# Pre-norm attention with an FP4 feed-forward on eight cores: centred output weights, rstd behind gate and up, eight quantisation steps, six runs

## The chip, the cores and the metric

The kernel runs on the 8 cores of one Trainium2 chip, with no traffic between them. Each core computes every eighth token (256 of 2048). A time is the device time of the slowest core, in microseconds, over one execution.

## The reference

```python
x = x + attention(layernorm(x))        # 2048 tokens, width 128, 16 heads of 8, causal, softmax with max subtracted
x = x + ffn(layernorm(x))

def attention(x):                      # q, k, v projections; num / (sum(e) + 1e-8); output weights Wo
def ffn(x):                            # inner width 352
    gate, y = fp4_linear(x, w_gate), fp4_linear(x, w_up)
    return fp4_linear(silu(gate) * y, w_down)

def fp4_linear(x, w):                  # both operands quantised in blocks of 16 along the last dimension
    return fp4_quant_dequant(x) @ fp4_quant_dequant(w).T
# fp4_quant_dequant: scale = max|block| / 6; |x/scale| rounded to 0, .5, 1, 1.5, 2, 3, 4, 6; times scale
```

## The kernel before

**Setup.** Tokens come in five blocks: "q" (the core's own 256 tokens, two tiles) and the key chunks 0 to 3 (four tiles of 128 tokens each). For each block: layernorm statistics on VectorE (L1042, L1045), rstd on GpSimd with a power of -0.5 (L858, L860), the normed tokens on VectorE (L1052), their transposes on TensorE (L1220), copied by ScalarE (L967), and the q or k projection (L1226). A projection is split into three bf16 parts whose sum is the fp32 value. ScalarE casts part 1 and part 2 (L942, L946, L952). VectorE forms the rest after part 1 (L719, L724) and part 3 (L728); for chunk 3 GpSimd does both. For q, VectorE also multiplies by the head scale, with two heads side by side (L1059). Six DMAs for each block ("spread", L814 on SP's queue, L882 on GpSimd's) lay the parts into the rows of QP and KP so that one bf16 product sums the part products. ScalarE also fills rows of ones in KP (L922), and copies the value projection (L975, L977).

**Attention.** RUNS lists (first row group, last row group, quad of heads). A row group is 32 of the core's tokens, a quad is four heads, and a segment is four row groups, 128 tokens. Each run is cut into units of one segment. For a unit, TensorE computes the scores of its rows against all their keys, a bank of 512 at a time (L1159, the causal strip added by L1164), and VectorE reduces each bank to maxima (L1024). L1031 combines them, GpSimd splits the negated maximum into three parts (L895 to L901), TensorE turns them (L1235), and ScalarE writes them into QP (L982). The scores are then computed again, transposed and with the maximum subtracted ("prob", L1180). ScalarE takes the exponential (L932), GpSimd zeroes the causal triangle (L851), and TensorE multiplies by the values ("pv", L1207) into one accumulator bank. At a run's end ScalarE copies it ("acc", L938), TensorE transposes it (L1240), and VectorE divides by the denominator (L1071 to L1077).

**Feed-forward of one segment m.** attn_T (L1244, L987), the output projection (L1247), x1 = that + x (L1085), statistics (L1089, L1091), rstd on GpSimd (L905, L907), the normed fx (L1095). quantise() works on two halves in nine dependent steps (L772 to L790). Then the transpose f_T (L1251, L989), gate and up (L1260), tanh (L959), silu times up (L1105, L1108), nine quantisation steps for each half of hg, transposes (L1267, L996), the down projection (L1275), y (L1115), and the store. Three more jobs quantise the weights, after the last maximum. Batches of idle products (L1129) stand wherever the order has "warm" steps.

**Order.** make_orders() (L433) simulates the engines with the costs in STAGES and writes one instruction order for each engine and the PSUM bank of each step. It picks the open step with the lowest rank(). BANK_SHARE limits how many banks scores and probs hold at once. Everything else is semaphore waits.

## Time and profile before

| what | us |
|---|---|
| median of 3 runs (range) | 112.58 (111.45 to 120.09) |
| profiled execution | 111.48 |
| its span on the slowest core, 6 | 109.7 |
| spans of the other cores | 107.5 to 108.9 |
| busy time on core 6: PE, VectorE, ScalarE, GpSimd | 97.3, 91.2, 70.1, 50.9 |

A busy time counts when an engine executes, whether or not the end waits for it; PE's includes the idle products (20.7). The chain of work that ended last says what the end waited for, and the table of stretches says in which stage.

### The profile page before, as it was taken

What the parts mean: (1) busy time and instruction counts of PE and PEld (TensorE: products, weight loads), DVE (VectorE), ACT (ScalarE), POOL (GpSimd) and SP (SyncE); (2) the same over time, 40 slices, a digit from 0 to 9 for tenths busy, and PEclk for the clock granted to TensorE, in tenths of its full rate; (3) what the DMA queues carried; (4) which work ended last, traced back from release to release, by engine and by line L of the source; (5) the groups of instructions that cost most, each with busy time, mean ns of one, the idle gap of its engine ahead of it and who ended that gap; (6) DMA issues with size and microseconds to landing.
All of it is one profiled execution on the core that took longest, in us unless ns stands there. A gap on an engine that the chain in (4) does not pass through costs nothing.

```text
span 109.7 us, 5480 instructions; the slowest of 8 cores (107.5 to 109.7 us)
## 1 busy us (share of the span) xinstructions
PE 97.3 (89%) x2315; PEld 76.3 (70%) x2315; DVE 91.2 (83%) x284; ACT 70.1 (64%) x160; POOL 50.9 (46%) x162
## 2 busy tenths in 40 slices
PE   2969999989978998699999999979899797929997
PEld 2958777757657774576776667868668565919896
DVE  4838999698999999999999999999957706994941
ACT  3970347937846967299998798969898773002220
POOL 7553659736968644501561144616662250209000
PEclk9999999999999999999999999999999999999999
DMA  1986085898630200000000000000000000000000
GB/s 22 256 254 197 3 215 160 254 269 215 182 106 0 54 9 6 0 6 0 6 0 6 6 0 6 6 6 6 6 0 6 6 0 0 6 0 0 6 24 24
DMA packets 4823, 6.38 MB, mean 58 GB/s; under 512 B 640, under 2 KB 3712, under 8 KB 4800
## 3 DMA queue, kind: packets, MB, share of 16 engines
q1 hardware_dynamic: 4032, 4.21, 14.1%
q0 software_dynamic: 480, 1.31, 4.2%
q10 hardware_dynamic: 288, 0.52, 2.0%
q8 instruction: 18, 0.29, 1.1%
q14 instruction: 5, 0.04, 0.1%
HBM read 1.98 MB, written 0.13 MB: 19 GB/s over the span
## 4 chain that ended last, share of the span: by engine, by line
DVE 49%; PE 35%; DMA 7%; issue 3%; ACT 3%; POOL 1%; SPq 0%; ACTq 0%
DVE part_max L1024 37%; DMA x_sb<-x_keys 7%; PE ps L1129 6%; PE ps L1207 5%; PE ps L1180 5%; PE ps L1226 4%; PE ps L1230 3%; PE ps L1260 2%; PE ps L1275 2%; DVE stats L1042 2%; PE ps L1220 1%; PE ps L1159 1%; DVE neg_max L1031 1%; ACT probs L932 1%; DVE xn L1052 1%
## 5 line engine op out<-in xcount | busy, mean ns | idle before, releaser
L932 ACT ACTIVATE probs<-ps 128x384 f32<-128x384 f32 (+6 forms) x104 | 42.8, 453 | 8.6 <-PE ps L1180 6.2
L1024 DVE TENSOR_REDUCE part_max<-ps 128x1 f32<-128x512 f32 (+2 forms) x74 | 44.2, 669 | 0.4 <-PE ps L1159 0.4
L1180 PE MATMUL ps<-QP,KP 128*32 128x256 bf16 (+11 forms) x704 | 34.8, 249 | 1.0 <-issue 0.7
L1159 PE MATMUL ps<-KP,QP 128*32 128x512 bf16 (+1 forms) x320 | 28.6, 360 | 1.1 <-DVE part_max L1024 0.6
L1207 PE MATMUL ps<-probs,V 128*9 128x128 f32 (+11 forms) x704 | 27.9, 248 | 0.6 <-POOL probs L851 0.6
L851 POOL TENSOR_SCALAR_AFFINE_SELECT probs<-probs 128x64 f32<-128x64 f32 (+1 forms) x72 | 18.6, 270 | 18.2 <-ACT probs L932 17.0
L1180 PEld LDWEIGHTS ps<-QP,KP 128*32 128x32 bf16 x704 | 18.6, 96 | 7.0 <-DVE part_max L1024 1.8
L1129 PE MATMUL ps<-ident_b 128*128 128x128 bf16 x298 | 20.7, 230 | 2.0 <-POOL ident_b L838 2.0
L1129 PEld LDWEIGHTS ps<-ident_b 128*128 128x128 bf16 x298 | 19.6, 104 | 2.7 <-POOL ident_b L838 2.0
L1207 PEld LDWEIGHTS ps<-probs,V 128*9 128x9 f32 x704 | 16.0, 90 | 3.7 <-POOL probs L851 0.9
L1159 PEld LDWEIGHTS ps<-KP,QP 128*32 128x32 bf16 x320 | 9.8, 95 | 4.3 <-DVE part_max L1024 1.2
L1164 PE MATMUL ps<-strip_mask,ident_b 128*32 128x256 bf16 x128 | 8.9, 272 | 0.0
L982 ACT CAST QP<-ps 3x512 bf16<-3x512 f32 (+1 forms) x10 | 4.9, 494 | 3.2 <-PE ps L1235 3.0
L895 POOL CAST neg_parts<-neg_max 128x4 bf16<-128x4 f32 (+1 forms) x10 | 2.3, 226 | 9.2 <-DVE neg_max L1031 9.2
L1226 PE MATMUL ps<-xn_T,wa 128*128 128x512 f32 (+1 forms) x10 | 5.1, 596 | 0.2
L1235 PE MATMUL ps<-ident_b,neg_parts 128*3 128x128 bf16 x32 | 3.4, 218 | 2.0 <-DVE part_max L1024 1.7
L860 POOL TENSOR_TENSOR rstd<-var_eps,minus_half 128x4 f32<-128x4 f32 (+1 forms) x5 | 5.0, 1002 | 0.4
L946 ACT CAST parts<-qk_rest 128x512 bf16<-128x512 f32 x5 | 3.1, 618 | 3.3 <-DVE qk_rest L719 2.3
L1230 PEld LDWEIGHTS ps<-wa,xn_T 128*128 128x128 f32 x32 | 4.2, 193 | 1.4 <-issue 1.4
L882 POOL DMA_DIRECT2D KP<-parts x8 | 4.5, 561 | 0.6 <-ACT parts L952 0.6
L1220 PE MATMUL ps<-ident,xn 128*128 128x128 f32 x18 | 3.6, 297 | 1.1 <-DVE xn L1052 1.1
L1052 DVE TENSOR_SCALAR xn<-x_sb,mean_var,rstd 128x128 f32<-128x128 f32 x16 | 4.5, 351 | 0.1
(106 smaller groups left out, 128.7 us busy)
## 6 DMA issues: line engine op xcount, KB each, us to landing
KP<-parts SPq DMA_DIRECT2D x16, 128.0 KB, 2.8
KP<-parts POOLq DMA_DIRECT2D x8, 128.0 KB, 2.9
x_sb<-x_keys SPq DMA_DIRECT2D x3, 256.0 KB, 7.7
QP<-parts SPq DMA_DIRECT2D x4, 128.0 KB, 2.6
wgu_in<-w_gate_up SPq DMA_DIRECT2D x1, 352.0 KB, 7.2
wa<-w_attn ACTq DMA_DIRECT2D x1, 256.5 KB, 4.4
x_sb<-x_keys ACTq DMA_DIRECT2D x1, 256.0 KB, 7.5
QP<-parts POOLq DMA_DIRECT2D x2, 128.0 KB, 2.8
```

Of the source, the lines that this page charges most:

```text
L851: nc.gpsimd.affine_select(out=newest, in_=newest, compare_op=ALU.is_ge, fill=0.0, base=CORES - 1, pattern=[[0, heads], [CORES, SUB]], chan ...
L860: nc.gpsimd.tensor_tensor(rstd[:, k, 0:t], var_eps[:, k, 0:t], minus_half[:, 0:t], ALU.pow).then_inc(rstd_done, 1)
L932: nc.scalar.activation(probs[:, i % P_RING, 0:n], ps[:, bank_of[step], 0:n], ACT.Exp).then_inc(prob_done, 1)
L1024: ins = nc.vector.tensor_reduce(maxima[:, slots[0]:slots[-1] + 1:slots[-1] - slots[0] or 1], pieces, AX_X, ALU.max)
L1052: nc.vector.tensor_scalar(xn[:, n, t], tokens[:, t], mean_var[:, n, t, 0:1], rstd[:, n, t:t + 1], ALU.subtract, ALU.mult).then_inc(xn_done, 1)
L1129: pe.matmul(ps[:, ACC_BANK, OWN:OWN + P], ident_b[:], ident_b[:], start=True, stop=True, skip_group_check=True)
L1159: mm = pe.matmul(ps[GROUP * h:GROUP * (h + 1), slot, col:col + w], QP[:, 2 * g + k, head, GROUP * r:GROUP * (r + 1)], KP[:, 2 * g + k, k0: ...
L1164: mm = pe.matmul(ps[GROUP * h:GROUP * (h + 1), slot, col - STRIP:col], ident_b[:, 0:GROUP], strip_mask[:], start=False, stop=True, skip_gr ...
L1180: mm = pe.matmul(tile[c:c + GROUP, k * w:(k + 1) * w], KP[:, pair, kt * P + c:kt * P + c + GROUP], QP[:, pair, :, subs.start * SUB:subs.st ...
L1207: mm = pe.matmul(ps[rows:rows + DH + 1, ACC_BANK, end - n:end], V1[:, kt, g * QUAD + h, :], probs[:, i % P_RING, h % heads * n:(h % heads ...
L1226: mm = pe.matmul(bank[:, 0:w], wq if a[0] == "q" else wk, xn_T[:, n, 0:w], start=True, stop=True)
L1230: mm = pe.matmul(bank[:, t * P:(t + 1) * P], xn_T[:, n, t * P:(t + 1) * P], wv, start=True, stop=True)
```

## The change

- The softmax weights' output projection uses `wo_c`: Wo (its own load, `w_out`) less its mean over the outputs, with that mean as column 129. The core's own x is centred too (`xq_c`). The projection's result plus `xq_c` is then the centred input of the feed-forward, with its mean as column 129 (`fx`). It is quantised as it is, and the division by the deviation comes later: tanh takes `f_half` = rstd/2 as its scale, and the last product of silu takes `f_gate` = rstd squared/2. ScalarE sums the squares (`f_var`), GpSimd makes rstd (`f_rstd`) and x1 (`f_x1`). L1089, L1091 and L1095 are gone. The last step of quantising fx waits for both, as it overwrites fx.
- Quantisation has eight steps: one integer and-or gives twice or four times the rounding base's exponent, and max is folded into the add and the subtract. Step 7, the last, of most jobs is GpSimd's.
- The three bf16 parts: TensorE adds minus the part just cast into the projection's own bank (`minus_ident_b`), so each part is one cast from PSUM. Seven of the fifteen casts are VectorE's. Head scaling moves into the weights (`wq_heads`). Chunk 0 is normed by ScalarE.
- Loads: chunks 1 to 3 wait for chunk 0, all on SP. The feed-forward weights wait for the last spread.
- RUNS has six runs, eight units instead of ten. Two diagonal strips in one bank are masked by one set of products.
- The denominator's epsilon is added by ScalarE's copy (`acc`). `norm_out` multiplies by 36 columns of the identity, where out_T transposed.
- make_orders() picks by the longest way to the end plus a bias; other costs, banks (4 and 4), patience and warm steps (44, 32, 26 where there were 64, 26, 26).

```diff
-EXPONENT = 0x7F800000
+TWO_OR_FOUR = 0x40800000
+TO_ROUND_BASE = 0x0B400000
 ROUND_BASE = 1.5 * 2.0 ** 22
...
-Q_STEPS = 9
-W_SLACK = 1.5
+Q_STEPS = 8
+W_SLACK = 1.1604
...
-RUNS = [(0, 2, 3), (0, 2, 2), (0, 4, 1), (0, 4, 0), (2, 8, 2), (2, 8, 3), (4, 8, 0), (4, 8, 1)]
+RUNS = [(0, 4, 3), (0, 4, 1), (4, 8, 3), (0, 8, 2), (0, 8, 0), (4, 8, 1)]
...
-SPLIT_ON_VEC = ("q", 0, 1, 2)
+CASTS_ON_VEC = (("q", 2), (0, 1), (0, 2), (1, 1), (2, 1), (3, 0), (3, 1))
+NORM_ON_ACT = (0,)
 WEIGHTS_BEHIND = len(UNITS) - 1
-POOL_JOBS = {"w": (8,), "wd": (), "x": (), "h": (6, 7, 8)}
...
-ACT_LOADS = (1,)
-POOL_SPREADS = (("q", 3), ("q", 5), (0, 2), (0, 3), (0, 5), (1, 1), (1, 2), (2, 2), (3, 0), (3, 1))
+POOL_JOBS = {"w": (7,), "wd": (7,), "x": (), "h": (7,), "last h": (7,)}
...
-BANK_SHARE = {"score": 3, "prob": 1}
...
+BANK_SHARE = {"score": 4, "prob": 4}
...
-RANK = {"score": 37.03, "max": -74.32, "ffn": 160.68, "weights": -1.44, "setup": (-28.54, -20.12, -5.47, -10.71, 10.58),
-        "proj_v": 177.37, "pv_lag": -112.58}
...
+BIAS = {"score": 6.0829, "max": -59.5973, "prob": 1.4093, "pv": 6.2191, "w": 51.3304, "wd": -66.0344, "weights_T":
+        23.4807, "ffn": -0.5057, "ffn_T": -1.4056, "norm": -2.0634, "setup": (-2.53, 14.7951, -2.0103, 3.7499, -8.625),
+        "proj_v": -10.4955}
...
-                choices.append((max(ready, clock[eng]) + other, rank(step), ready, step))
+                choices.append((max(ready, clock[eng]) + other, 0.0 if eng == "dma" else (1001.0 if step[1] == "start" else 1000.0) if kind == "warm" else bias(step) - to_end[step, eng], ready, step))
...
+            kind, b = step
+            part = ("proj", "part_2", "part_3").index(kind)
+            if kind == "proj":
+                eng.wait_ge(shared_filled, filled(step))
+            else:
+                eng.wait_ge(rest_filled, rest_no[step] + 1)
+            copy(parts[:, block_no(b), part], ps[:, bank_of["proj", b]]).then_inc(cast_done[kind][cast_engine(b, part)], 1)
...
+                if job[0] == "x" and i == Q_STEPS - 1:
+                    eng.wait_ge(x1_done, job[1] + 1)
+                    eng.wait_ge(f_total_done, job[1] + 1)
...
-                ins = unit.scalar_tensor_tensor(out=blocks(a), in0=blocks(data), scalar=TIE_DOWN, in1=per_block(inv),
+                ins = unit.scalar_tensor_tensor(out=blocks(a), in0=blocks(data), scalar=-TIE_DOWN, in1=per_block(inv),
                                                 op0=ALU.mult, op1=ALU.mult)
             elif i == 4:
-                ins = unit.tensor_scalar(m.bitcast(I32), a.bitcast(I32), EXPONENT, None, ALU.bitwise_and)
+                ins = unit.tensor_scalar(m.bitcast(I32), a.bitcast(I32), TWO_OR_FOUR, TO_ROUND_BASE, ALU.bitwise_and, ALU.bitwise_or)
             elif i == 5:
-                ins = unit.tensor_scalar(m, m, 1.0, ROUND_BASE, ALU.max, ALU.mult)
+                ins = unit.scalar_tensor_tensor(out=a, in0=m, scalar=ROUND_BASE, in1=a, op0=ALU.max, op1=ALU.add)
             elif i == 6:
-                ins = unit.tensor_tensor(a, a, m, ALU.add)
-            elif i == 7:
-                ins = unit.tensor_tensor(a, a, m, ALU.subtract)
...
+                    if c > 0:
+                        sp.wait_ge(x_loaded[0], 16)
                     sp.dma_start(x_sb[:, c], x_keys[c]).then_inc(x_loaded[c], 16)
...
+                elif kind == "centre":
+                    pool.wait_ge(wo_summed, 1)
+                    n = link(nc.gpsimd.tensor_scalar(wo_c[:, D:D + 1], wo_total[:], 1.0 / D, None, ALU.mult))
+                    pool.wait_ge(means_done, tiles_until("q"))
+                    for m in range(SEGS):
+                        mean = mean_var[:, block_no("q"), m, 0:1]
+                        link(nc.gpsimd.tensor_copy(xq_c[:, m, D:D + 1], mean))
+                        link(nc.gpsimd.tensor_scalar(xq_c[:, m, 0:D], x_q[:, m], mean, None, ALU.subtract))
+                    pool.wait_ge(pool_chain, n)
+                    pool.wait_ge(wo_loaded, 16)
+                    nc.gpsimd.tensor_scalar(wo_c[:, 0:D], wo_in[:], wo_c[:, D:D + 1], None, ALU.subtract).then_inc(centred, 1)
+                elif kind == "f_x1":
+                    m = a[0]
+                    wait_drained(pool, ("out_proj", m))
+                    nc.gpsimd.tensor_scalar(x1[:, m], fx[:, m, 0:D], fx[:, m, D:D + 1], None, ALU.add).then_inc(x1_done, 1)
                 elif kind == "f_rstd":
...
+                    pool.wait_ge(f_total_done, m + 1)
+                    n = link(nc.gpsimd.tensor_scalar(f_var_eps[:, one], f_total[:, one], 1.0 / D, LN_EPS, ALU.mult, ALU.add))
                     pool.wait_ge(pool_chain, n)
-                    nc.gpsimd.tensor_tensor(f_rstd[:, m:m + 1], f_var_eps[:, m:m + 1], minus_half[:, 0:1],
-                                            ALU.pow).then_inc(f_rstd_done, 1)
+                    n = link(nc.gpsimd.tensor_tensor(f_rstd[:, one], f_var_eps[:, one], minus_half[:, 0:1], ALU.pow))
+                    pool.wait_ge(pool_chain, n)
+                    n = link(nc.gpsimd.tensor_scalar(f_half[:, one], f_rstd[:, one], 0.5, None, ALU.mult))
+                    pool.wait_ge(pool_chain, n)
...
+                elif kind == "ln_norm":
+                    b = a[0]
+                    n = block_no(b)
+                    act.wait_ge(bias_done, bias_no["ln_bias", b] + 1)
+                    tokens = x_q if b == "q" else x_sb[:, b]
+                    for t in range(block_tiles(b)):
+                        nc.scalar.activation(xn[:, n, t], tokens[:, t], ACT.Identity, scale=rstd[:, n, t:t + 1],
+                                             bias=norm_bias[:, n, t:t + 1]).then_inc(xn_done["act"], 1)
...
+                    nc.scalar.activation(acc_sb[:, g, GROUP * lo:GROUP * hi], ps[:, ACC_BANK, 0:GROUP * (hi - lo)],
+                                         ACT.Identity, bias=den_eps[:]).then_inc(acc_drained, 1)
+                elif kind in ("proj", "part_2", "part_3"):
+                    cast(act, nc.scalar.copy, step)
+                elif kind == "f_var":
+                    m = a[0]
+                    wait_drained(act, ("out_proj", m))
+                    nc.scalar.activation(squares[:, m], fx[:, m, 0:D], ACT.Square,
+                                         accum_out=f_total[:, m:m + 1]).then_inc(f_total_done, 1)
...
+                    act.wait_ge(f_gate_done, m + 1)
                     nc.scalar.activation(th[:, m, half * HALF:(half + 1) * HALF], ps[:, bank, 0:HALF], ACT.Tanh,
-                                         scale=0.5).then_inc(tanh_done, 1)
+                                         scale=f_half[:, m:m + 1]).then_inc(tanh_done, 1)
...
-                    nc.vector.tensor_scalar(den[:, run, 0:n], heads[:, :, :, DH], DEN_EPS, None, ALU.add).then_inc(den_done, 1)
...
+                    nc.vector.reciprocal(rden[:, run, 0:n], out_T[:, :, :, DH]).then_inc(rden_done, 1)
                     vec.wait_ge(rden_done, out_no[step] + 1)
...
+                    nc.vector.tensor_tensor(attn[:, segs[0]:segs[-1] + 1, g], out_T[:, :, :, 0:DH],
+                                            rden[:, run, 0:n].unsqueeze(3).broadcast_to([P, n, QUAD, DH]),
+                                            ALU.mult).then_inc(shared_drained["vec"], 1)
...
+                    nc.vector.tensor_tensor(fx[:, m], ps[:, bank, 0:D + 1], xq_c[:, m], ALU.add).then_inc(shared_drained["vec"], 1)
...
+                elif kind in ("part_2", "part_3"):
+                    b, part = a[0], ("part_2", "part_3").index(kind)
+                    wait_cast(pe, b, part)
+                    pe.wait_ge(idents_ready, 2)
+                    pe.matmul(ps[:, bank_of["proj", b]], minus_ident_b[:], parts[:, block_no(b), part], start=False, stop=True,
+                              skip_group_check=True).then_inc(rest_filled, 1)
...
-                        mm = pe.matmul(bank[:, 0:D], attn_T[:, a[0]], wo, start=True, stop=True)
+                        pe.wait_ge(centred, 1)
+                        mm = pe.matmul(bank[:, 0:D + 1], attn_T[:, a[0]], wo_c[:], start=True, stop=True)
```

## Rows read from the trace of the kernel before

**Rows 1.** The page: the chain that ended last, by engine.

```profile
DVE 49%; PE 35%; DMA 7%; issue 3%; ACT 3%; POOL 1%; SPq 0%; ACTq 0%
```

**Rows 2.** Stretch, length, busy PE, PEld, DVE, ACT, POOL; clock, DMA share, GB/s.

```profile
27.40:50.00 22.60, 19.79 (x667) 14.33 (x659) 22.43 (x42) 15.71 (x44) 12.81 (x49) 1.00 0.17 44
50.00:70.20 20.20, 20.15 (x609) 14.39 (x612) 20.03 (x39) 18.00 (x44) 8.20 (x38) 1.00 0.02 4
70.20:82.20 12.00, 10.95 (x373) 8.73 (x361) 10.51 (x37) 10.58 (x26) 6.42 (x17) 1.00 0.02 4
82.20:90.35 8.15, 7.06 (x233) 5.48 (x231) 3.91 (x25) 6.41 (x16) 2.78 (x10) 1.00 0.01 4
```

**Rows 3.** Critical chain, core 6: start us, length us, what.

```profile
1.25 7.30 DMA x_sb<-x_keys
...
62.37 7.79 DVE part_max L1024 x13
```

**Rows 4.** DMA issues, core 6: tensor, queue, count, KB each, us to landing.

```profile
KP<-parts SPq DMA_DIRECT2D x16, 128.0 KB, 2.8
...
x_sb<-x_keys SPq DMA_DIRECT2D x3, 256.0 KB, 7.7
```

**Rows 5.** Timeline of setup, core 6: start us, us, engine, line, operation.

```profile
1.72 1.28 ACT L922 ACT_TABLE_LOAD   x1 [1.72 <-PEq L1333]
...
5.01 0.49 DVE L1042 BATCH_NORM_STATS2 stats<-x_q 128x6 f32<-128x128 f32 x2
...
8.57 0.87 DVE L1042 BATCH_NORM_STATS2 stats<-x_sb 128x6 f32<-128x128 f32 x4 [0.92 <-DMA x_sb<-x_keys]
...
22.55 0.40 PE L1159 MATMUL ps<-KP,QP 128*32 128x512 bf16 x4 [0.34 <-DMA KP<-parts]
```

**Rows 6.** Groups of instructions, shapes apart, core 6: count, busy us, mean ns.

```profile
L1052 DVE TENSOR_SCALAR xn<-x_sb,mean_var,rstd 128x128 f32<-128x128 f32 x16 | 4.5, 351 | 0.1
...
L728 DVE TENSOR_TENSOR parts<-qk_rest,parts 128x512 bf16<-128x512 f32 x4 | 2.7, 679 | 0.7 <-ACT parts L946 0.7
...
L719 DVE TENSOR_TENSOR qk_rest<-ps,parts 128x512 f32<-128x512 f32 x3 | 2.0, 680 | 0.2 <-ACT parts L952 0.2
...
L932 ACT ACTIVATE probs<-ps 128x64 f32<-128x64 f32 x8 | 1.8, 224 | 2.6 <-PE ps L1180 2.6
```

**Rows 7.** The same view: the other two instructions of the split that VectorE loses.

```profile
L724 DVE TENSOR_TENSOR qk_rest<-qk_rest,parts 128x512 f32<-128x512 f32 x1 | 0.7, 701 | 0.0
...
L1059 DVE TENSOR_TENSOR qk_rest<-ps,head_scale 128x512 f32<-128x512 f32 x1 | 0.7, 662 | 0.0
```

**Rows 8.** Timeline of the end, core 6: start us, us, engine, line, operation.

```profile
90.35 0.27 ACT L938 COPY acc_sb<-ps 128x128 f32<-128x128 f32 x1 [0.25 <-PE ps L1207]
...
91.27 0.16 DVE L1071 TENSOR_SCALAR den<-ps 128x4 f32<-128x4 f32 x1 [4.26 <-PE ps L1240]
...
93.32 0.29 DVE L1085 TENSOR_TENSOR x<-ps,x_q 128x128 f32<-128x128 f32 x1
...
95.80 0.35 DVE L772 TENSOR_REDUCE q_scale<-fx 128x4 f32<-128x64 f32 x2
...
96.97 0.32 DVE L784 TENSOR_SCALAR q_m<-q_m 128x64 f32<-128x64 f32 x2
...
103.25 0.24 DVE L784 TENSOR_SCALAR q_m<-q_m 128x176 f32<-128x176 f32 x1
...
104.48 0.34 DVE L790 TENSOR_TENSOR hg<-q_a,q_scale 128x176 f32<-128x176 f32 x1
...
107.45 0.29 DVE L1115 TENSOR_TENSOR y_sb<-ps,x 128x128 f32<-128x128 f32 x1 [1.93 <-PE ps L1275]
```

**Rows 9.** Busy time by stretches, core 2: columns as in rows 2.

```profile
94.00:95.00 1.00, 0.00 (x0) 0.00 (x0) 1.00 (x10) 0.00 (x0) 0.00 (x0) 1.00 0.00 0
...
96.00:98.00 2.00, 2.00 (x13) 1.94 (x13) 0.18 (x2) 0.27 (x1) 1.90 (x4) 0.50 0.00 0
```

**Rows 10.** Timeline of VectorE after the last maximum, core 6.

```profile
82.39 0.29 DVE L1085 TENSOR_TENSOR x<-ps,x_q 128x128 f32<-128x128 f32 x1 [1.30 <-PE ps L1247]
```

467 lines of the change are left out of this document (239 added, 228 removed).

## The prediction, made before the changed kernel ran

> **What bounds the kernel now.** I read the page's chain first: 49% VectorE, 35% PE, little else [rows 1]. The busy times by stretches [rows 2] say where each of them rules. From 27.4 to 70.2 us VectorE is busy 42.46 of 42.8 us, and the chain there is one reduction after another, thirteen in 7.79 us, 0.60 each [rows 3]. From 70.2 to 90.35 the reductions are over. What is left is exponentials and products that lagged behind: PE is busy 18.0 of 20.15 us and ScalarE 17.0. From 90.35, the last copy of the accumulator, to the end at 109.7 it is one serial chain for the second segment's feed-forward, 19.35 us [rows 8]. Ahead of it all, VectorE waits for chunk 0 until 8.57, and the first score product starts at 22.55 [rows 5]. So there are four stages: a setup that is a chain of transfers and small steps, a stage whose length is VectorE's work, a backlog shared by PE and ScalarE, and a tail in which only latency counts.
>
> **Setup and the reductions.** The end of the reductions is set by when VectorE starts its unbroken work and by how much it has.
>
> How much: it loses three subtractions from the bank (2.0), four for part 3 (2.7) and the norming of one chunk, four of sixteen instructions of 4.5 in all (1.1) [rows 6], and one rest and the head scaling (0.7 and 0.7) [rows 7]: 7.2 us. It gains seven casts of 512 columns from PSUM. The nearest row is the reduction of 512 columns from PSUM at 0.60 [rows 3]; the subtraction, which also writes 512, gives 0.68 [rows 6]. I take 0.60, so 4.2, and 0.6 for eight small ones (scaling of the q weights, bias, epsilon, sum of Wo). Net -2.4; with 0.68 it is -1.8. The reductions themselves stay: 36,864 columns in 72 banks for 36,864 in 74.
>
> When: chunk 0 was issued at 1.25 and took 7.30 us [rows 3], as six other loads shared the engines with it; 256 KB took 7.7, while a 128 KB transfer took 2.8 among others [rows 4]. Now only x_own, the attention weights and chunk 0 (576 KB) go first. Bounds are 2.8 and 7.3; I take about 3.8, which lands at 5, behind the q statistics (5.01 to 5.5 now, a little later with the two epsilon instructions). Chunk 0's statistics then start at 6.2, not 8.57: -2.4. Chunks 1 to 3 wait for that landing, are issued from 5 on, and land by 9 to 10; VectorE needs chunk 1 at 7.5, so this wait may cost it up to 1. SP stands in that wait with nothing else queued until the first spread, which needs part 1 of q at about 10. Spreads come from the same two queues as before, 30 in all, and the weights' load behind them is not needed before the last maximum.
>
> VectorE's line thus gives -2.4 - 2.4 = -4.8. The chain to the first score must allow it: chunk 0's norm on ScalarE (four instructions; the nearest row is an exponential of 64 columns at 0.22 and 0.17 of fixed cost, so some 1.3 for four), then three casts and two corrections by PE in one bank, in place of cast, subtract, cast, subtract. Both have five links of about the same length, but nothing stands in q's way on VectorE any more. I get 18.3 to 19 for 22.55, -3.5 to -4.2. I take **-4.3** for the end of the reductions and of the first prob alike. Bounds: 0, if the longer hold on ScalarE eats it, and -6, if the order has no hole.
>
> A rule bears on the norm moved to ScalarE. The row shows 224 ns for 64 columns with immediate operands [rows 6]. The Trainium skill, ScalarE: Activation LUTs, What ACT_TABLE_LOAD costs, puts about 93 ns on each per-partition pointer operand; here are two. By it the four norms would take some 0.7 us more and the first score come that much later, an estimate from that page; the sum above does without it. No row here has a pointer operand on both scale and bias.
>
> **The backlog.** Six runs in place of eight: counting the loops gives 96 exponentials for 104 over the same 34,816 columns, 640 prob matmuls for 704, 320 pv matmuls for 352, 96 mask matmuls for 128. The fixed part of an exponential, from 224 ns at 64 columns [rows 6], is about 0.17, so ScalarE saves 1.4. PE saves 128 issues at some 27 ns, eight in 0.22 us, 1.7 at most less the columns that stay, about 1.3. Only part of it lies behind the last maximum, where ScalarE is busy 84% and PE 89% [rows 2]: **-0.5**. The extra identity products of the split (10 of 512 bf16 columns; a group of four score products of that width took 0.40 [rows 5], so 0.4 each at most) fall in setup, where PE otherwise runs idle products. They cost nothing; without that cover, up to 4 on PE's line.
>
> **The tail.** Counted from the copy at 90.35 [rows 8]. The epsilon step goes: 91.27 to 91.47, -0.20. After x1 at 93.61 came statistics, rstd and norm until the first quantisation step at 95.80; now it starts at once: -2.15. GpSimd's power and ScalarE's squares run beside the seven steps that follow; they are needed by the eighth step (x1, squares) and by tanh, over 3 us later. If that cover is gone, GpSimd's four small instructions cost at most 0.5. One step fewer: 0.23 in x (96.97 to 97.20 for both halves) and 0.4 in h (two of 0.24, of which the overlap takes a little). The last multiplication of one half of h goes to GpSimd (0.48 there, 0.34 here) and frees 0.25 on VectorE's line. Against that, the accumulator copy, tanh and GpSimd's hand-over take some 0.25 more. Sum **-3.0**.
>
> What was in the gaps of this chain, the first segment's quantisation of h, must lie elsewhere. It has the 1.4 us ahead of the output projection and the 2 us between f_T and tanh. The first segment is complete only with the fifth of six runs, one run (about 8.2 us) ahead of the last copy. Before, it was complete earlier, but its x1 came at 82.39 all the same [rows 10], 8 us ahead; so nothing is lost by that.
>
> **Sum.** -4.3 - 0.5 - 3.0 = -7.8. Span 109.7 becomes 101.9, and the profiled execution's 111.48 becomes **103.7**. The median of the runs shown, 112.58, is 1.1 above that execution, and its lowest 0.03 below; within 2% is about what can be told from no change, so faster means below 110.3.
>
> **Rivals.**
> 1. *The backlog doesn't move* (15%). PE is busy 20.15 of 20.2 us from 50 to 70.2 and ScalarE 18.0 [rows 2], so earlier maxima might only make a longer queue. Then the last copy gains only the 1.4 us of the exponentials: -1.4 - 3.0 = -4.4, 107.1. Against it: from 27.4 to 50 ScalarE is busy only 15.7 of 22.6, and that stretch starts earlier too.
> 2. *A better order* (12%). Four prob banks and priority by the way to the end close half of ScalarE's 6.9 us of idle time from 27.4 to 50: -2.5 more, 101.2.
> 3. *The first segment spills into the tail* (8%). Its VectorE work is 2.3 for x, 1.3 for silu and 3.7 for h, 7.3; the gaps named hold 3.4. If none of it is done before the last copy, 3.9 lands on the chain: 107.6. It decides if gate and up of segment 0 come after the last copy. They do now, partly, as PE was full.
> 4. *Table switches*, the other side (3%). The trace has one table load, 1.28 us [rows 5], for exp, tanh and copies. The change adds Identity on six accumulator copies, between exponentials, and Square on two. If these were in another set, six copies cost two loads each, 15.4 us on ScalarE, most of it exposed as it is the busy engine of the backlog: -7.8 + 15.4 gives 119. It decides from eight loads on. The Trainium skill, ScalarE: Activation LUTs, Table sets: the hidden batching unit, says that functions come in sets and cheap ones like copy and identity are in every set. By it there is no second load; that exp and tanh share one here agrees.
> 5. *The clock falls* (4%, about 111). Core 2's PE idles in 94 to 95 and then runs at 0.50 of its clock, 1.2 GHz, in 96 to 98 [rows 9]. If the new order leaves such a hole in the backlog, 8 us of PE work at half clock cost up to 8: within 2% or just above. Against it: the idle stretch of the tail gets shorter.
>
> **Numbers.** Forecast (58%) 103.7, its own range 102 to 105.5. From rival 2 at 101.2 to rival 3 at 107.6 lies over 80%: I give 101.0 to 108.2. Faster takes cases 1 to 3 and the forecast, less their edges: 0.91; same 0.05; slower 0.04.
>
> **What would show it.** Chunk 0's statistics near 6.2; first score product near 18.5; last neg_max near 66; one table load; the last accumulator copy near 85.5; 0.0 to 0.1 between the output projection's addition and the first quantisation step; 16.3 us from that copy to the end. If the copy stays at 89 while maxima end at 66, rival 1 holds. It is all wrong if VectorE has holes of more than 2 us before the last maximum.

## The result, and the profile after

| | before | after |
|---|---|---|
| median, us (range) | 112.41 (111.45 to 120.09) | 108.47 (108.36 to 108.71) |
| ratio to before, 95% interval | | 0.968 [0.961, 0.975] |
| profiled execution, us | 111.48 | 108.71 |
| span of the slowest core | 109.7 | 106.5 |

The 112.41 before is the median of four executions, the three of the table above and 112.25; the one of 120.09 fell in a slower state that some executions show, and the ratio is taken without it.

The change makes the kernel faster by 3.2%. The forecast was 103.7, with a range of 101.0 to 108.2: the direction was right, the gain was less than half of the forecast, and the time lies just above the range.

Where it went shows when each core's span is cut at three events of its timeline: the first score product, the last `neg_max`, the last copy of the accumulator. These are medians over the eight cores (medians of parts don't add up to the median of the spans), with the forecast, which was made on core 6.

| stage | before | after | difference | forecast |
|---|---|---|---|---|
| start to first score product | 21.43 | 24.01 | +2.6 | -3.5 to -4.2 |
| first score product to last maximum | 47.63 | 47.98 | +0.35 | about 0 |
| last maximum to last accumulator copy | 18.98 | 14.36 | -4.6 | -0.5 |
| that copy to the end | 19.50 | 19.89 | +0.4 | -3.0 |

None of the three terms of the sum came out as forecast. A gain in the third stage, far larger than its forecast, pays for losses where gains were expected.

The page after, the chain that ended last by engine, on its slowest core, 2 (answers to [rows 1]; PE is TensorE, DVE VectorE, ACT ScalarE, POOL GpSimd):

```profile
PE 74%; DVE 16%; POOL 3%; issue 3%; ACT 2%; ACTq 0%; POOLq 0%; DVEq 0%
```

VectorE's 49% became 16, PE's 35% became 74. By this chain the kernel has changed its bound; the experiments show how far that holds. Busy time by stretches of core 2 after, columns as in [rows 2]; the stretches are the end of setup, the stage of the maxima in two parts, and the backlog:

```profile
12.00:24.00 12.00, 11.94 (x81) 8.46 (x78) 8.63 (x27) 6.88 (x14) 8.12 (x14) 1.00 0.77 213
24.26:50.00 25.74, 24.83 (x719) 16.23 (x719) 25.05 (x45) 16.34 (x40) 8.26 (x38) 1.00 0.35 80
50.00:72.20 22.20, 22.07 (x615) 14.22 (x615) 20.01 (x36) 17.22 (x45) 12.71 (x57) 1.00 0.02 4
72.20:86.60 14.40, 13.81 (x463) 11.33 (x452) 10.34 (x44) 12.21 (x35) 9.66 (x30) 1.00 0.02 5
```

PE is busy 72.65 of these 74.34 us. VectorE, busy 42.46 of 42.8 us before, now has 2.2 us of holes in 22.2 from 50 on. From the first score product to the last maximum on core 2 it was busy 46.8 of 47.6 us before and 45.1 of 48.0 after: its work there fell by 1.7, and the time saved became waiting. Holes of more than 2 us ahead of the last maximum are what the prediction had named as the sign that it is all wrong.

**Setup.** Timeline of setup after, core 2, VectorE, ScalarE and PE (answers to [rows 5]):

```profile
6.08 0.87 DVE L1096 BATCH_NORM_STATS2 stats<-x_sb 128x6 f32<-128x128 f32 x4
...
8.86 0.16 DVE L1112 SCALAR_TENSOR_TENSOR norm_bias<-mean_var,rstd 128x4 f32<-128x4 f32 x1 [1.02 <-POOL rstd L895]
```
```profile
9.22 0.37 ACT L1020 COPY xn_T<-ps 128x256 f32<-128x256 f32 x1 [2.03 <-PE ps L1277]
9.62 1.65 ACT L991 ACTIVATE xn<-x_sb,norm_bias,rstd 128x128 f32<-128x128 f32 x4
```
```profile
2.25 6.70 PE L1177 MATMUL ps<-ident_b 128*128 128x128 bf16 x67 [2.25 <-POOL ident_b L871]
8.79 0.39 PE L1277 MATMUL ps<-ident,xn 128*128 128x128 f32 x2
9.02 0.83 PE L1177 MATMUL ps<-ident_b 128*128 128x128 bf16 x12
...
11.45 0.61 PE L1277 MATMUL ps<-ident,xn 128*128 128x128 f32 x4
...
22.51 1.05 PE L1295 MATMUL ps<-wa,xn_T 128*128 128x128 f32 x8
23.40 0.83 PE L1265 MATMUL ps<-parts,minus_ident_b 128*128 128x512 bf16 x2
24.26 0.40 PE L1207 MATMUL ps<-KP,QP 128*32 128x512 bf16 x4
```

Chunk 0's statistics start at 6.08, where 6.2 was forecast. But the normed q, ready at 7.85, is transposed only at 8.79, behind 67 idle products; ScalarE copies it at 9.22 and can norm chunk 0 only behind that copy, at 9.62 where the bias was there at 9.02. The transpose of chunk 0 comes at 11.45. It came at 11.52 before, from statistics at 7.54: the whole lead is gone. From there to the first score product PE has hardly a gap, and no spread is awaited at its end.

**The backlog.** Groups of PE's products by line from 7 us to the last accumulator copy, core 2: probs and pv, before, then after (count, busy us, mean ns). Products of 32 columns of the array run side by side: a group of four score products of 512 columns took 0.40 in all [rows 5], and one of them 0.38. So times of groups overlap, and a busy time here says for how long at least one product of the group was under way, not what the group costs:

```profile
L1180 PE MATMUL ps<-QP,KP 128*32 128x256 bf16 (+11 forms) x704 | 34.3, 249 | 0.2 <-DVE part_max L1024 0.2
L1207 PE MATMUL ps<-probs,V 128*9 128x128 f32 (+11 forms) x704 | 27.9, 248 | 0.8 <-issue 0.5 <-POOL probs L851 0.2
```
```profile
L1229 PE MATMUL ps<-QP,KP 128*32 128x256 bf16 (+15 forms) x640 | 26.2, 257 | 0.0
L1256 PE MATMUL ps<-probs,V 128*9 128x128 f32 (+15 forms) x640 | 25.4, 257 | 0.0
L1265 PE MATMUL ps<-parts,minus_ident_b 128*128 128x512 bf16 x10 | 3.6, 381 | 0.1
```

The prob products occupy 8.1 us less. The corrections are new, 3.6.

**The tail.** Timeline of the end after, core 2, VectorE (answers to [rows 8]; between 93.05 and 101.96 the steps of both segments' h stand mixed and are left out):

```profile
85.14 0.29 DVE L1140 TENSOR_TENSOR fx<-ps,xq_c 128x129 f32<-128x129 f32 x1 [2.41 <-PE ps L1318]
...
89.35 0.29 DVE L1140 TENSOR_TENSOR fx<-ps,xq_c 128x129 f32<-128x129 f32 x1 [0.77 <-PE ps L1318]
89.68 0.34 DVE L803 TENSOR_REDUCE q_scale<-fx 128x4 f32<-128x64 f32 x2
...
91.43 0.35 DVE L819 TENSOR_TENSOR fx<-q_a,q_scale 128x64 f32<-128x64 f32 x2
91.70 0.32 DVE L1152 SCALAR_TENSOR_TENSOR th<-th,ps 128x176 f32<-128x176 f32 x1
...
94.58 0.34 DVE L1152 SCALAR_TENSOR_TENSOR th<-th,ps 128x176 f32<-128x176 f32 x1 [0.48 <-ACT th L1012]
...
101.62 0.34 DVE L819 TENSOR_TENSOR hg<-q_a,q_scale 128x176 f32<-128x176 f32 x1
...
104.23 0.29 DVE L1163 TENSOR_TENSOR y_sb<-ps,x 128x128 f32<-128x128 f32 x1 [0.72 <-PE ps L1346]
```

The first quantisation step follows the addition at once (89.64 to 89.68; 93.61 to 95.80 before): the 2.15 is there. But segment 0's addition comes at 85.14, only 1.5 us ahead of the last accumulator copy at 86.61, where it was 8 us ahead before. So all of segment 0's gate and up, silu and h are done behind that copy, between and among the steps of segment 1. PE in the same stretch:

```profile
90.69 2.00 PE L1177 MATMUL ps<-ident_b 128*128 128x128 bf16 x33
92.54 0.28 PE L1322 MATMUL ps<-ident,fx 128*128 128x128 f32 x1
...
94.53 6.36 PE L1177 MATMUL ps<-ident_b 128*128 128x128 bf16 x111
```

Quantised x is ready at 91.78, and its transpose waits until 92.54 behind 33 idle products.

### The profile page after: what moved, and what is told of

Same layout as the page of the kernel before. It is cut to its first block, busy times and chain, and to the rows that moved or that the text cites. A ratio compares the mean times of both kernels' runs of the same rounds, so it can differ in the third digit from the quotient of the medians.

```text
span 106.2 us, 5220 instructions; the slowest of 8 cores (105.6 to 106.5 us)
## 1 busy us (share of the span) xinstructions
PE 99.8 (94%) x2188; PEld 76.1 (72%) x2190; DVE 86.4 (81%) x254; ACT 66.6 (63%) x153; POOL 52.3 (49%) x172
## 3 DMA queue, kind: packets, MB, share of 16 engines
q0 software_dynamic: 528, 1.44, 5.1%
## 4 chain that ended last, share of the span: by engine, by line
PE 74%; DVE 16%; POOL 3%; issue 3%; ACT 2%; ACTq 0%; POOLq 0%; DVEq 0%
PE ps L1177 18%; DVE part_max L1078 14%; PE ps L1229 13%; PE ps L1256 12%; PE ps L1207 10%; PE ps L1289 4%; PE ps L1331 3%; PE ps L1295 3%; PE ps L1277 2%; PE ps L1308 2%; PE ps L1346 2%; PE ps L1213 2%; PE ps L1265 1%; PE ps L1300 1%; ACT probs L983 1%
## 5 line engine op out<-in xcount | busy, mean ns | idle before, releaser
L1078 DVE TENSOR_REDUCE part_max<-ps 128x1 f32<-128x512 f32 (+1 forms) x72 | 44.3, 680 | 3.1 <-PE ps L1213 1.8
L983 ACT ACTIVATE probs<-ps 128x512 f32<-128x512 f32 (+9 forms) x96 | 38.2, 510 | 8.2 <-PE ps L1229 6.1
L1229 PE MATMUL ps<-QP,KP 128*32 128x256 bf16 (+15 forms) x640 | 26.4, 257 | 0.1
L1256 PE MATMUL ps<-probs,V 128*9 128x128 f32 (+15 forms) x640 | 25.5, 257 | 0.0
L1229 PEld LDWEIGHTS ps<-QP,KP 128*32 128x32 bf16 x640 | 15.5, 96 | 6.3 <-ACT probs L983 1.1
L1035 ACT CAST QP<-ps 3x512 bf16<-3x512 f32 x8 | 4.6, 577 | 7.1 <-PE ps L1300 6.9
L1213 PE MATMUL ps<-strip_mask,ident_b 128*32 128x256 bf16 (+1 forms) x96 | 7.7, 308 | 0.4 <-issue 0.4
L737 DVE CAST parts<-ps 128x512 bf16<-128x512 f32 x7 | 4.7, 683 | 2.1 <-PE ps L1289 1.7
L737 ACT CAST parts<-ps 128x512 bf16<-128x512 f32 x8 | 4.5, 585 | 2.9 <-PE ps L1289 1.9
L1020 ACT COPY xn_T<-ps 128x512 f32<-128x512 f32 (+1 forms) x5 | 2.7, 544 | 3.6 <-PE ps L1277 3.6
```

The source lines that it names most:

```text
L737: copy(parts[:, block_no(b), part], ps[:, bank_of["proj", b]]).then_inc(cast_done[kind][cast_engine(b, part)], 1)
L983: nc.scalar.activation(probs[:, i % P_RING, 0:n], ps[:, bank_of[step], 0:n], ACT.Exp).then_inc(prob_done, 1)
L1078: ins = nc.vector.tensor_reduce(maxima[:, slots[0]:slots[-1] + 1:slots[-1] - slots[0] or 1], pieces, AX_X, ALU.max)
L1213: mm = pe.matmul(ps[GROUP * h:GROUP * (h + 1), slot, col - masked:col], ident_b[:, 0:GROUP], strip_mask[:, 0:masked], start=False, stop=Tr ...
L1229: mm = pe.matmul(tile[c:c + GROUP, k * w:(k + 1) * w], KP[:, pair, kt * P + c:kt * P + c + GROUP], QP[:, pair, :, subs.start * SUB:subs.st ...
L1256: mm = pe.matmul(ps[rows:rows + DH + 1, ACC_BANK, end - n:end], V1[:, kt, g * QUAD + h, :], probs[:, i % P_RING, h % heads * n:(h % heads ...
```

## The experiments

All times are medians in us. A ratio is to the kernel before, measured again beside each run (111.21 to 112.16). Stage times are of core 2 unless said, against the kernel after (first score product 24.26, last maximum 72.24, last copy 86.61, end 106.5). The kernel after was not measured again, but where a run leaves a stage alone, its length comes back: 47.98, 14.36 and 19.90 with the loads not staged, for 47.98, 14.36 and 19.89 (medians of the cores).

**Is VectorE still the bound?** Reductions over half the columns, in both kernels:

```diff
-    tensor_reduce(maxima[...], pieces, ...)
+    tensor_reduce(maxima[...], pieces[:, :, 0:w // 2], ...)
```

> The changed kernel, same order of work, but each reduction of a score bank reads only half of its columns, so the maxima are taken over half of the keys. VectorE's work in the score stage falls by 72 times about 0.27 us, 19 us. Theory P (PE's own queue of work sets the end of attention, from about 12 us on; VectorE only follows): little moves, at most 1.5 us of the places where PE waited for a bank, 107 to 108.5. Theory V (the prediction's: VectorE's reductions set the end of that stage): the last maximum comes 10 us earlier or more and the end 3 us or more, below 105.5.

> The kernel before, same order, with each reduction of a score bank cut to half of its columns: maxima over half of the keys, some 19 us less work on VectorE. The same cut took 1.7 us from the changed kernel. Theory V (before, VectorE's reductions set the last maximum, which sets the end, as its chain of waits says): the last maximum comes 5 us earlier or more and the time falls by 3 us or more, below 108.5. Theory C (all engines stand close to each other in both kernels, and the fixed orders couple them, so that no cut on one alone pays): as in the changed kernel, -1 to -2.5, 109 to 111.

After: 106.76, ratio 0.958 [0.951, 0.965]. The last maximum comes 2.05 earlier, the last copy 1.78. Three stretches from the first score product to the last copy:

```profile
24.23:50.00 25.77, 25.56 (x751) 17.38 (x752) 18.52 (x51) 16.69 (x41) 9.24 (x43) 1.00 0.35 80
50.00:70.20 20.20, 20.16 (x580) 13.90 (x572) 10.96 (x31) 16.59 (x41) 11.49 (x52) 1.00 0.02 4
70.20:84.80 14.60, 14.01 (x467) 11.51 (x460) 10.27 (x43) 12.42 (x35) 9.75 (x31) 1.00 0.02 4
```

VectorE's busy time falls from 55.4 to 39.7, some 15.7 us, and only 1.8 of it comes off: PE is busy 59.7 of 60.6. The time lies between what the two theories expected. Before: 110.28, 0.982 [0.977, 0.987]; the last maximum comes 2.9 earlier (69.13 to 66.19), the last copy 1.4 (87.91 to 86.49). So a faster VectorE alone was worth about 2 us in either kernel: its work did not set the length of this stage in the kernel before either, and the forecast took all of the work that VectorE lost for time.

**The mask strips of PE** (`if masked:` becomes `if False:`), alone and with the halved reductions:

> The changed kernel, same order, without the 96 products that add the causal strip to the scores (only the maxima lose the mask, the probs are masked as before). PE loses about 3.4 us of columns, 32,768 in four row groups. Theory P: the last accumulator copy comes 2.5 to 3.4 us earlier and the time falls by as much, to 105 to 106. Theory V: no change, 108 to 108.6, as VectorE does the same work.

> The changed kernel with both cuts at once: reductions over half of the columns and no strip products. Alone they gave -1.7 (106.76) and -0.25 (108.22). Theory C (PE and VectorE are balanced, a cut on one leaves the other): together clearly more than the sum, -3.5 or more, 105 or less. Theory X (something else sets the pace, such as ScalarE's exponentials, or PE's supply of instructions): about the sum, -1.9 to -2.5, 106 to 106.6.

108.22 and 105.7. From the first score product to the last copy it is 62.05 and 59.96, for 62.35 in the kernel after and 60.60 with halved reductions. Without strips and with VectorE as it is, only 0.3 comes off there; with VectorE halved, 0.64 (0.9 in the median of the cores). In PE's queue the strips do cost time, as each group of four holds back the score products behind it:

```profile
24.47 0.29 PE L1213 MATMUL ps<-strip_mask,ident_b 128*32 128x256 bf16 x4
24.58 0.83 PE L1207 MATMUL ps<-KP,QP 128*32 128x512 bf16 x12
```

That is 0.11 us for a group of 256 columns. With 16 such groups and 8 of twice the width some 3.5 us of PE's queue are gone (an estimate from these rows), and a tenth to a quarter of it comes off. The first run ends where theory V had it, and theory P, PE's queue as the bound, is refuted by it. The second was to tell a balance of the two engines (105 or less) from another limit (106 to 106.6); its 105.7 fits neither. In it VectorE is busy 39.4 of 60.0 us and PE still 58.2, though 96 products are gone. So a PE that is busy for 97% of a stage still has room, and neither engine's amount of work alone, nor the two together, is shown to set this stage. What does, stays open.

**Setup: what sets the first score product?** Three candidates: PE's own queue, the landing of the spreads, the load of the chunks.

```diff
-    pe.matmul(ps[:, bank_of["proj", b]], minus_ident_b[:], parts[:, block_no(b), part], ...)
+    pe.matmul(ps[:, bank_of["proj", b], 0:16], minus_ident_b[:], parts[:, block_no(b), part, 0:16], ...)
```

> The changed kernel, same order, with the ten products of the split that add minus a part to the projection's bank cut from 512 to 16 columns (the parts 2 and 3 of q and k are then wrong, and q is scaled down to keep the exponentials finite). PE loses ten times about 0.2 us in setup. Theory P: setup is a PE queue from 12 us on, so the first score and the end come about 1.5 to 2 us earlier, 106.4 to 107. The prediction's reading, that these products cost nothing beside idle ones: the end stays within 0.4 of 108.5.

```diff
-            idle(WARM_UP)
+            idle(28)
```

> The changed kernel, same order, with 28 instead of 40 idle products ahead of PE's order. In the trace these run at about 12 per us until 8 us, the batch ends at 8.95 and the transposes of q begin at 8.79, although their input is there at 7.85. Theory I (the idle batch overruns its data and shifts the PE queue behind it): q's transposes start near 7.9, the first score and the end come 0.5 to 0.9 us earlier, 107.6 to 108. Against it (chunk 0's norm on ScalarE or its later links bind anyway): within 0.3 of 108.5.

> The corrections have 16 columns in place of 512 (so parts 2 and 3 are wrong in the other columns; the head scaling is made small so that no exponential overflows) and 28 idle products in place of 40 stand at the start. Alone these gave 0.65 and 0.83 at the first score product of core 2 (24.26 to 23.62 and 23.43). Theory that TensorE's queue alone sets it: the gains add, 22.6 to 22.9, and the last copy comes at 85.0 to 85.3, median 107.0 to 107.2. Theory that the spreads' landing stands right behind that queue: 23.2 to 23.5, no better than the better one alone, median 107.5 to 107.8.

107.91, 107.66, 107.05. The first score product comes at 23.62, 23.43 and 22.82, the last copy at 86.00, 85.64 and 85.02. The gains of 0.64 and 0.83 add up to 1.44, and what is gained there arrives whole at the last copy (1.59). The fewer idle products alone bring seven of eight cores to 23.42 to 23.43, the short corrections with them all eight to 22.82: the corrections cost 0.6, and the idle products 0.6 in the median of the cores (24.01 to 23.43), up to 0.83 on core 2. So PE's queue sets it, and the spreads do not stand right behind it. With both cuts PE waits 0.29 for VectorE's cast ahead of the last correction, so the chain of casts stands close behind.

```diff
-                        sp.wait_ge(x_loaded[0], 16)
+                        pass
```

> One edit in the kernel after: chunks 1 to 3 are issued at once and no longer wait for the landing of chunk 0. If the staging is what brought chunk 0's statistics from 8.57 to 6.08, they go back to 7.5 to 8.6 here. If TensorE's queue sets the first score product, that costs it at most 0.5 (24.26 becomes 24.3 to 24.8), as 12 to 24 us are full of its work anyway, and the median stays within 0.6 of 108.5. If chunk 0's chain sets it, the first score product comes 1.5 to 2.5 later and the median is 110 to 111.

108.54, ratio 0.972, for 108.47 and 0.968 in the kernel after: no measurable difference. Chunk 0's statistics start at 6.08 again. So the wait of chunks 1 to 3 is not what brought them forward; what is left of the change to the loads, above all that the feed-forward's weights no longer go with them, was not tried alone. On core 2 the first score product came at 23.43 all the same. Cores of this one run tell why: first idle batch's end, transpose of q, first score product:

| core | batch of 67 ends | transpose of q | first score product |
|---|---|---|---|
| 2 | 7.41 | 7.64 | 23.43 |
| 6 | 8.13 | 7.96 | 23.43 |
| 0 | 8.52 | 8.35 | 23.82 |
| 4 | 8.82 | 8.66 | 24.13 |

A batch that ends later than about 8 holds back everything behind it. In the kernel after it ended between 8.27 and 8.95 on all eight cores.

**The attention: runs, banks, order.** The eight runs of before in the kernel after, then the banks of before (3 for scores, 1 for probs), each with the biases, casts and spreads chosen anew:

```diff
-RUNS = [(0, 4, 3), (0, 4, 1), (4, 8, 3), (0, 8, 2), (0, 8, 0), (4, 8, 1)]
+RUNS = [(0, 2, 3), (0, 2, 2), (0, 4, 1), (0, 4, 0), (2, 8, 2), (2, 8, 3), (4, 8, 0), (4, 8, 1)]
```

> The changed kernel with the eight runs and ten units of the kernel before; biases, patience, casts and queues searched anew for them by the kernel's own planner. 128 more small products on PE and eight more exponentials on ScalarE. If the six runs brought the gain of attention (first score to last accumulator copy 62.3 us for 66.4 to 67.8): that stretch is 64 to 66 and the time 110 to 112. If the new order and bank shares brought it, and not the runs: under 1 us more than 108.5.

```diff
-BANK_SHARE = {"score": 4, "prob": 4}
+BANK_SHARE = {"score": 3, "prob": 1}
```

> The kernel after with the banks shared as before (3 for scores, 1 for probs, in place of 4 and 4), and with the order's biases, the engines of the casts and the queues of the spreads chosen anew for it. Theory of the banks: the four prob banks are what shortened the stage from the last maximum to the last accumulator copy from 18.8 to 20.2 us to 14.4; then this kernel has 17 to 20 there, the last copy comes 3 to 4 us later than at 86.6, and the median is 111 to 113. Theory of the order alone: the new way of picking steps closed the holes, and the banks are worth less than 1 us: 108 to 109.5.

Eight runs: 109.23, 0.8 above; first score product to last copy 63.5 for 62.35. So the runs, each with an order of its own, are worth about 1 us. Banks 3 and 1: 117.87, ratio 1.057 [1.051, 1.062], more than even the theory of the banks expected. From the last maximum to the last copy it is 23.0 for 14.36, at a granted clock of 1.00 there (it was 0.96 between the first score product and the last maximum). But the kernel before, with the same 3 and 1, its eight runs and an order made for them, needs 18.98 there. So up to 4.0 of the 8.6 can be the worse order of this run, and 4.6 is what is left for the banks and the rest of the change. PE's prob products by line, banks 3 and 1, and eight runs:

```profile
L1227 PE MATMUL ps<-QP,KP 128*32 128x256 bf16 (+15 forms) x640 | 32.9, 258 | 0.1
```
```profile
L1227 PE MATMUL ps<-QP,KP 128*32 128x256 bf16 (+11 forms) x704 | 28.8, 249 | 0.2
```

The same 640 products occupy 32.9 us with one prob bank and 26.2 with four; going from 704 to 640 at four banks takes 2.6 off. Together these are more than the 8.1 by which before and after differ. As each product's own mean is the same (257 ns), what changes is how many run beside others; that this closer packing is also what shortens the stage is argued, not shown. The order is not separated from the banks here, as a fair run with other banks needs another order.

**The tail: is centring worth its 2.15?** In the kernel after, the last segment's first quantisation step waits until GpSimd's rstd is there:

```diff
                     wait_drained(eng, ("out_proj", job[1]))
+                    if job[1] == SEGS - 1:
+                        eng.wait_ge(f_gate_done, SEGS)
```

> The changed kernel, same order, except that the first quantisation step of the second segment's fx waits for f_gate, GpSimd's last word on rstd, as the norm before the change had to. That gives back the 2.3 us that the centring takes out between the projection's addition and this step. If centring is worth its full latency in the tail, the time rises by 2 to 2.5, to 110.5 to 111. If the tail is set by the amount of VectorE's work and not by this chain, it rises as well, since the queue is in order, but less where another wait was behind it: under 1.5.

110.11, 0.982 [0.979, 0.985], 1.6 above the kernel after. The wait stands in VectorE's timeline:

```profile
88.53 0.29 DVE L1142 TENSOR_TENSOR fx<-ps,xq_c 128x129 f32<-128x129 f32 x1 [0.77 <-PE ps L1320]
91.19 0.35 DVE L805 TENSOR_REDUCE q_scale<-fx 128x4 f32<-128x64 f32 x2 [2.36 <-POOL f_gate L964]
```

Of these 2.36 us the end sees 1.7 (21.58 from the last copy to the end, for 19.89), as in the kernel after some 0.6 of them are hidden by the idle products ahead of x's transpose.

**Did segment 0 spill into the tail?** Its quantisation of h is left out; then also 12 steps of idle products before h:

```diff
+    for eng in ("vec", "pool"):
+        orders[eng] = [s for s in orders[eng] if s[:1] != ("quant",) or s[1][:2] != ("h", 0)]
```
```diff
-                    if a[0] != "start" or not values_seen:
+                    if (a[0] != "start" or not values_seen) and not (a[0] == "h" and a[1] < 12):
```

> The changed kernel, same order, without the sixteen quantisation steps of the first segment's h (its down projection uses h as it is). All of them stand behind the last accumulator copy in the trace. Theory S (they spilled into the tail and took back what the centring saved, rival 3 of the prediction): from the last accumulator copy to the end 16.5 to 17.5 us in place of 19.9, and the time 2.5 to 3.5 lower, 105 to 106. Rival (the tail is bound by PE's queue with its idle batches, or by the latency of segment 1 alone): under 1 us, 107.5 to 108.5.

> The run without the quantisation of segment 0's h (108.28) moved nothing, but its trace shows VectorE done with both halves of segment 1's h at 99.0 and PE's batch of 111 idle products holding the transposes behind it until 99.9 and 101. So here the same kernel with twelve steps, 36 products or 2.0 us, taken out of that batch. Theory S (segment 0's work fills the tail, and the batch that was sized for it hid its removal): the time falls by a further 1.8 to 2.3, to 106 to 106.5. Theory L (segment 1's own latency sets the tail): no change, 108.0 to 108.3.

The first alone gave 108.28, next to nothing. PE's timeline says why:

```profile
93.70 6.36 PE L1179 MATMUL ps<-ident_b 128*128 128x128 bf16 x111
99.89 0.38 PE L1343 MATMUL ps<-ident,hg 128*88 128x128 f32 x2
```

VectorE was through with h at 99.02, but the planned batch of 111 idle products held the transposes. With 36 products fewer it is 106.28, ratio 0.955 [0.952, 0.958], and from the last copy to the end 17.9 for 19.9 in the median of the cores. Both were needed to see the spill: it costs 2.0. VectorE ends the last step of h 2.1 earlier behind the last copy, too (12.9 for 15.0). The run with banks 3 and 1 points the same way with nothing left out: there segment 0's addition comes 6.4 us ahead of the last copy (90.22 and 96.60), and from that copy to the end it is 17.6.

**Eight steps alone, in the kernel before** (all jobs but h of segment 0):

```diff
-                ins = unit.tensor_scalar(m.bitcast(I32), a.bitcast(I32), EXPONENT, None, ALU.bitwise_and)
+                ins = unit.tensor_scalar(m.bitcast(I32), a.bitcast(I32), 0x40800000, 0x0B400000, ALU.bitwise_and, ALU.bitwise_or)
```

> [...] Taken from its tail are 0.23 (x) and about 0.45 (h). If steps are on the path as the prediction had it: -0.6 to -0.8, a ratio of 0.993 to 0.995 to before. If PE's idle batches, sized for nine steps, hold the next transpose: -0.2 or less, 0.998 to 1.0.

111.22, ratio 0.998 [0.994, 1.002]. From the addition to the transpose of x it is 4.73 for 4.95 in the median of the cores, the 0.23 of the step; the median of the times does not show it.

**Fewer idle products where they stood in the way.** In the kernel after, 28 for 40 products at the start, 4 steps fewer ahead of x's transpose and 1 ahead of h's; then the same with a newly planned order:

> The changed kernel with idle products taken out where they ran past their data: 28 for 40 at the start (alone 107.66), seven batches for eleven ahead of the second segment's f_T, which stood 0.66 us behind its input, and one batch fewer ahead of the h transposes. If f_T's delay is on the path of the tail: 0.5 to 0.7 below 107.66, so 107.0 to 107.2. If VectorE's work on segment 0 fills the time anyway: 107.5 to 107.7. If the clock falls for want of products: above 108.5, with a granted clock below 1.00 in the tail.

> The kernel after with 28 idle products at the start, 4 fewer before the second segment's f_T and 1 fewer before h, as in the run with trimmed idle products (106.89), and with biases, casts and queues of spreads chosen anew by the planner's own time (105.76 where it plans 106.58 for the kernel after). If its plan is true of the chip to a few tenths, the median is 106.0 to 106.4. If the plan's engine costs are off where the order changes (as in setup, where it plans the first score product at 22.2 and the chip had 24.3), there is no gain: 106.7 to 108.

The first gives 106.89, ratio 0.961 [0.956, 0.965], with 104.7 to 104.8 on all eight cores: the fastest kernel here that computes the whole reference. First score product 23.46, x's transpose 2.57 after its addition (3.19), last output 102.51 (104.23). The second gives 112.27, 1.008 [1.004, 1.013] of the kernel before, where 108 was the most that was expected. Its first score product comes at 21.94, 1.5 earlier, but the last maximum at 74.13, 2.85 later. Three stretches to the last copy:

```profile
21.90:50.00 28.10, 27.60 (x743) 18.93 (x748) 27.26 (x53) 18.08 (x42) 11.39 (x45) 1.00 0.34 91
50.00:74.10 24.10, 23.37 (x638) 16.32 (x630) 19.92 (x38) 18.24 (x46) 12.92 (x58) 1.00 0.01 3
74.10:87.20 13.10, 11.84 (x424) 10.17 (x412) 8.72 (x28) 11.30 (x31) 9.06 (x25) 1.00 0.02 5
```

PE is busy 62.8 us there for 60.7 in the kernel after, and idles 2.5 for 1.6. An early start of the scores is no gain by itself. The tail is longer as well, 21.4 for 19.1 in the median of the cores, and there the granted clock fell on every core: on core 2 PE was busy 1.00 of 2 us from 88 to 90 and 1.16 of 2 from 90 to 92, and the clock was 0.61 and then 0.54 until 94; on core 5 it was 0.50, 1.2 GHz, from 92 to 96. Which of its choices costs this was not tried.

## Why the prediction came out as it did

**The time.** On core 6, from which the forecast was made, the last copy moved from 90.35 to 85.77, -4.6, where the sum had -4.8 and the list of signs "near 85.5". That this fits is luck: maxima were to end near 66 and end at 71.41, and the backlog gave -5.8 for -0.5. The copy at 90.35 was also the latest of eight cores (the others 87.69 to 88.98). From the copy to the end it is 19.83 for 19.35, +0.5 where -3.0 was forecast. This term is 3.5 of the 5.0 between 103.7 and the profiled 108.71. Core 2 ends 0.9 later than core 6, as its first batch of idle products took longer; of the rest 0.2 is the last copy's and 0.4 lies outside the spans.

**The bound.** "A stage whose length is VectorE's work" was the step on which the first term stood, and it failed. On core 2 VectorE is busy 1.7 us less in that stage and the stage is 0.35 longer; with another 15.6 less it is 2.0 shorter. Both engines were busy for almost all of it ([rows 2]: PE 20.15 and VectorE 20.03 of 20.2 from 50 to 70.2), and the forecast used PE's share only for a rival. PE's share is no bound either, as the run without strips shows.

**Setup and the reductions, -4.3; measured +2.9 by the medians of the stages.** The transfer was right (statistics at 6.08 for 6.2, one table load of 1.28). But its base was not: 8.57 on core 6 is the latest of eight, and the median is 7.44, so it gained 1.4 and not 2.4. In the same way 22.55 for the first score product is the latest of eight cores whose median is 21.43. Two steps failed. The chain to the first score was taken to keep its length as "nothing stands in q's way on VectorE any more". That holds for VectorE, but the idle batch on PE and then ScalarE's queue stood there, and chunk 0's lead of 1.5 on core 2 was lost before its transpose; the batch costs 0.6 in the median. And of the corrections "They cost nothing; without that cover, up to 4 on PE's line": cut to 16 columns, they give 0.6 back. The cover was idle products that the kernel before had on PE in setup, 4.4 us of them between 9.8 and the first score product, for 2.4 after in that stretch. Besides, before, chunk 3's transpose and projections (2.8) came behind the first score products; now all four chunks' come ahead of them. That part of the later first score product is moved work: the stages behind it no longer have it. With both costs taken out it comes at 22.82, where 18.3 to 19 was forecast; the 2.8 apart, the rest was not traced.

**ScalarE's norm, about 1.3 in the prediction.** Four took 1.65 (the row at 9.62 above), 0.41 each. The copy of the accumulator, 0.27 before [rows 8], takes 0.37 as Identity with a pointer as its bias. The Trainium skill, ScalarE: Activation LUTs, What ACT_TABLE_LOAD costs, puts about 93 ns on a pointer operand; the 0.10 here agrees. By it the prediction had estimated 0.7 us more for the four norms; they took 0.35 more than the 1.3 of the sum.

**The backlog, -0.5; measured -4.6.** The term was for fewer instructions, and those gave about 1. What it put at nothing is the other banks and the other order: with the eight runs of before and all else of the kernel after, from the first score product to the last copy it is 63.4 for 66.6 (medians of the cores). With banks 3 and 1 again it is longer than before (70.1), but with an order of its own, so how the gain divides between banks and order stays open. Rival 2 named the four banks and the order, but counted them in ScalarE's idle time, and its price of 2.5 is not the half of 6.9 that it names (3.45). The trace has 640 pv products for 704, where the prediction counted 320 for 352; at its 27 ns each that is 0.9 us more of PE's time saved.

**The tail, -3.0; measured +0.4.** Three of its parts were right: 2.15 for centring (the wait on rstd takes back 1.7 of it, with 0.6 hidden by idle products), 0.20 for epsilon (addition 2.74 behind the copy, 2.97 before), 0.23 for a step of x. The step that failed is "Before, it was complete earlier, but its x1 came at 82.39 all the same [rows 10], 8 us ahead; so nothing is lost by that". After, on core 2, segment 0's last accumulator copy came at 80.97, 5.6 us ahead of the last one and not a whole run of 8.2; its transposes and projection took until 85.14, with the copy of attn_T (83.87) behind seven exponentials in ScalarE's queue. So its addition came 1.5 us ahead of the last copy and not 8. Rival 3 (8%) described this, at 3.9; it costs 2.0, and the idle products ahead of x's transpose another 0.6 (3.19 for 2.57). Together that is 2.6 of the 3.4 between forecast and measurement; the rest was not traced further.

**The other rivals.** Rival 1 (last copy gains only 1.4) has the last copy's gain about right for core 2, 1.3 (1.9 in the median of the cores), by a wrong way: maxima came later and the backlog shrank. Table switches didn't occur: there is one load. Nor did the clock fall: it is 1.00 on all cores after. In the profiled execution before it was 0.984 in the mean on cores 2, 4 and 5, and their tails took 20.9 to 21.2, the others' 19.4 to 19.5; the new tail is free of that 1.5.

## What to carry to other kernels

Work taken off an engine that is busy for almost all of a stage isn't time: here 15.7 us less on VectorE were worth 2, and some 3.5 less in PE's queue 0.3. Take the work out in a run of its own, in the kernel before, and price the change by what comes off. Idle products planned by a fixed count sit in PE's queue like any work; look at each transpose or product that starts right at the end of such a batch, and cut the batch, before believing that a chain in front of it doesn't matter. When work moves between stages, ask when each segment's last input of the tail is there, and not only the last one's. And take the base of a forecast from all cores: the slowest one's stages are the extremes.

## What the runs showed of the hardware

The idle products at the start do not all take the same time at the same granted clock of 1.00. In the kernel after, core 2, by stretches of one us, PE alone (length, busy, count, clock, DMA share, GB/s):

```profile
6.00:7.00 1.00, 1.00 (x12) 1.00 0.04 4
7.00:8.00 1.00, 1.00 (x13) 1.00 0.67 170
8.00:9.00 1.00, 1.00 (x17) 1.00 1.05 381
```

Twelve per us, 83 ns each, until some point; 111 in 6.36 us, 57 ns each, in the tail. The point differs by core and by run: in the run without staged loads the count rose to 21 on core 2 between 5 and 6 us, and on core 4 only between 8 and 9. So the same 67 products end between 7.41 and 8.95, and a count that fits on one core delays another. What moves that point was not found.

The spreads of K that SP issues took 4.4 us to land on core 6, for 2.8 before [rows 4]. PE does not wait for them at the first score product, not even where that comes at 22.82; why they are slower was not tried.
